# Unread products on TensorE in the pauses ahead of four stages

**Trace summary.** How to read it: one execution, slowest core, us unless ns; L and a number is a source line. 1 busy time by engine, 2 the same in 40 slices (tenths; PEclk the granted TensorE clock), 3 DMA queues, 4 the chain that set the end, 5 groups by cost and what they waited for, 6 DMA issues and landing times. The chain is left out here.

```text
span 937.3 us, 12755 instructions
## 1 busy us (share of the span) xinstructions
PE 742.0 (79%) x3168; PEld 545.0 (58%) x3169; DVE 436.3 (47%) x1069; ACT 373.2 (40%) x798; POOL 302.0 (32%) x473
## 2 busy tenths in 40 slices
PE   3688899899974399999345898899887938999970
PEld 3575667667653156666233787787766723666640
DVE  3627687777752222222234467676754441222213
ACT  2456567786741112222142553565344311222210
POOL 2125466676662750000124245334521220000005
PEclk9679799999996589999776999999998967999995
DMA  6690511111010711111100000000000020111115
GB/s 195 210 353 3 182 46 57 57 57 38 31 57 11 226 45 45 45 43 42 39 12 12 12 12 23 12 17 17 23 12 1 12 68 28 45 45 45 45 43 176
DMA packets 42173, 57.14 MB, mean 61 GB/s; under 512 B 6665, under 2 KB 32785, under 8 KB 42129
## 3 DMA queue, kind: packets, MB, share of 16 engines
q1 hardware_dynamic: 25776, 35.35, 11.4%
q0 software_dynamic: 4512, 12.61, 4.4%
q10 hardware_dynamic: 11840, 8.68, 3.0%
HBM read 39.39 MB, written 17.24 MB: 60 GB/s over the span
## 5 line engine op out<-in xcount | busy, mean ns | idle before, releaser
L1432 DVE TENSOR_TENSOR f_h<-f_sg,f_b 128x512 f32<-128x512 f32 x42 | 28.9, 688 | 147.0 <-PE f_b L1391 147.0
L1624 PE MATMUL gb<-g_x1nT,g_up_W 128*128 128x256 f32 x384 | 89.6, 391 | 6.0 <-ACT g_x1nT L1720 6.0
L1391 PE MATMUL f_b<-gate,f_xT 128*128 x168 | 89.6, 659 | 3.3 <-ACT f_xT L1412 2.2
L1624 PEld LDWEIGHTS gb<-g_x1nT,g_up_W 128*128 128x128 f32 x384 | 73.9, 196 | 17.8 <-ACT g_x1nT L1720 5.7
L1391 PE MATMUL f_b<-up,f_xT 128*128 x168 | 82.6, 616 | 0.0
L1406 PE MATMUL f_b<-down,f_hT 128*128 x336 | 79.7, 380 | 1.9 <-DVE f_hT L1434 1.9
L1406 PEld LDWEIGHTS f_b<-down,f_hT 128*128 128x128 f32 x336 | 60.6, 190 | 8.8 <-issue 2.4
L933 DVE SCALAR_TENSOR_TENSOR mb<-xpre,conv_w,mb 128x256 f32<-128x256 f32 x144 | 59.8, 481 | 9.6 <-ACT mb L741 9.5
L2128 POOL DMA_INDIRECT gx<-slots_out,pos_i x16 | 15.4, 963 | 144.7 <-DMA slots_out<-f_y 140.1
L1417 ACT ACTIVATE f_sg<-f_b 128x512 f32<-128x512 f32 x42 | 25.1, 597 | 88.8 <-PE f_b L1391 88.8
L1434 DVE COPY f_hT<-f_b 128x512 f32<-128x512 f32 x42 | 29.0, 691 | 67.1 <-PE f_b L1398 67.1
(11 more groups left out here) (340 smaller groups left out, 1541.8 us busy)
## 6 DMA issues: line engine op xcount, KB each, us to landing
down<-csd SPq DMA_DIRECT2D x16, 512.0 KB, 3.8
f_xin<-slots_in SPq DMA_DIRECT2D x46, 128.0 KB, 2.0
slots_out<-f_y ACTq DMA_DIRECT2D x42, 128.0 KB, 1.7
gate<-in_L_ffn_gate_w_dram SPq DMA_DIRECT2D x1, 4096.0 KB, 14.5
up<-in_L_ffn_up_w_dram SPq DMA_DIRECT2D x1, 4096.0 KB, 16.6
slots_out<-zeros SPq DMA_DIRECT2D x1, 3200.0 KB, 14.1
down<-in_L_ffn_down_w_dram SPq DMA_DIRECT2D x1, 3072.0 KB, 15.7
x<-in_L_attn_a_u_dram ACTq DMA_DIRECT2D x4, 512.0 KB, 5.7
```

Source lines behind the costliest of these rows:

```text
L1391: last = pe.matmul(bank[:, :], xT[:, k, :], w[name][:, bass.ds(ex, 1), k, :].rearrange("p a f -> p (a f)"), start=(k == 0), stop=(k == KD ...
L1432: v.tensor_tensor(h[:, :], sg[:, :], b[2][:, :], ALU.mult).then_inc(h_done, 1)
L1624: last = pe.matmul(up_banks[f % 3][:, half * ST:(half + 1) * ST], w[name][:, k, f * P:(f + 1) * P], x1nT[:, k, :], start=(k == 0), stop=(k ...
```

**Starting point.**

| what | value |
|---|---|
| time, median of 3 (lowest, highest) | 936.6 us (935.89, 937.04) |
| profiled execution, its time and span | 939.08 us, 937.3 us |
| TensorE (PE) busy | 742.0 us, 79% of the span, 3168 instructions |
| VectorE, ScalarE, GpSimd busy | 47%, 40%, 32% |
| block 1, last router: PE idle before R1 / before R3 | 6.55 us (291.2 to 297.7) / 2.18 us |
| block 2: all engines enter / first data to PE / second tile's data | 311.9 / 317.9 / 327.9 us |
| block 3: PE idle ahead of the second pair | 14.67 us (to 498.8) |
| granted clock 285.0-287.5, 290.0-292.5, 292.5-295.0, 295.0-297.5 | 0.50, 0.76, 0.92, 0.50 |
| granted clock 455.0-457.5, 457.5-460.0, 460.0-475.0, 477.5-480.0, 480.0-482.5 | 1.00, 0.69, 0.50, 0.72, 1.00 |
| granted clock 722.5-727.5, 727.5-730.0, 730.0-732.5 (PE resumed at 722.9) | 0.50, 0.88, 1.00 |

**Reference program.**

```python
x = x + attn_a(layernorm(x))   # Mamba-like: projection, conv, chunked state scan
x = x + ffn(layernorm(x))      # 8 experts, each token goes to its best one
x = x + attn_b(layernorm(x))   # Griffin-like: two projections, conv, gated scan, MLP
x = x + ffn(layernorm(x))      # the same experts again

def ffn(x):
    route = sigmoid(x @ router_w); e = argmax(route)
    return max(route) * ((silu(x @ gate_w[e]) * (x @ up_w[e])) @ down_w[e])
```

**Patch.** A helper issues n matmuls of the identity (128x128) with a moving operand of 512 f32 columns into a bank that nothing reads before it is written anew. It is called at the end of block 1 (6 ahead of R1, 3 ahead of R3), at the start of both expert blocks (8), and in block 3 ahead of the first pair (16), between A1 and A2 of the first pair (6) and behind that A2 (14). No other engine's program changes.

```diff
+def keep_busy(pe, n, bank, c, moving):
+
+    for _ in range(n):
+        pe.matmul(bank[:, :], c["ident"][:, :], moving, start=True, stop=True)
...
         def pe_end(pe):
-            R["pe"][2](pe, NS - 2)
-            for piece in R["pe"]:
-                piece(pe, NS - 1)
+            R1, R2, R3 = R["pe"]
+            spare = winT[:, 0, 0:512]
+            R3(pe, NS - 2)
+            keep_busy(pe, 6, b[5], c, spare)
+            R1(pe, NS - 1)
+            R2(pe, NS - 1)
+            keep_busy(pe, 3, b[5], c, spare)
+            R3(pe, NS - 1)
             pe_group(pe)
...
                 for s in w["loaded"][1:]:
                     pe.wait_ge(s, 16)
+                keep_busy(pe, 8, b[5], c, w["gate"][:, 0, 0, :])
                 pe_x(pe, 0)
                 tiles(pe, pe_up, pe_down)
...
             def _(pe):
-                program(pe, all_of(pe_A0, pe_A1), pe_A2, pe_body, pe_end)
+                spare = w["left_W"][:, :, :].rearrange("p k f -> p (k f)")
+                busy = lambda n: lambda e, s, q: keep_busy(e, n, b[3], c, spare)
+                busy(16)(pe, 0, 0)
+                program(pe, all_of(pe_A0, pe_A1, lambda e, s, q: busy(6 * (1 - s))(e, s, q)), all_of(pe_A2, busy(14)), pe_body,
+                        pe_end)
```

**Predicted.** TensorE was taken to set the pace where the change acts, only after each stage has started. From 936.6, +3.5 +1.5 -2.5 -1.3 gave 937.8, plus 0.4 us for clock drops in later short pauses: 938.2 us, range 933.5 to 943.

**After the run.** Slower: a run takes 0.69% more time than it did.

With the products the kernel takes 939.77 us (median of 8 runs, 934.75 to 943.77) against 935.7 us for the kernel before in the same comparison (8 runs, 930.61 to 937.64): ratio 1.0069, 95% interval 1.0036 to 1.0102, or 6.5 us more, between 3.4 and 9.5. The profiled executions do not show the loss as a whole: 936.7 us of span after, 937.3 us before.

The account below looks back on a forecast made before the run.

Parts of the forecast that it names:

- Price of a product: Each unread product takes 0.94 us at full clock, 1.89 at half; clock rises after 5 to 8 us; sixteen need 18.
- The rival: Clock rises within 2 us; blocks 2, 3, 4 each lose 1.5 us less; time 933.7 us; chance of faster 0.24.
- What block 3 wins back: Block 3, second pair: full clock wins 3 us in projections, 1.5 us behind them, against gates 8 us late; net +3.5 us.
- Block 2: Experts: lateness partly hidden by the second tile's load wait; that tile at full clock gives 3 us; net -2.5 us.
- Block 4: Experts: eight products take about 10.2 us, 6.5 us late; full clock gives 5 us back; net +1.5 us.
- End of block 1: Six products (5.6 us) fit the 6.55 us pause; router work at full clock saves 1.3 us: -1.3 us.

**Why the prediction was right in its direction and short in its size.**

The main cause of the loss: the unread products outlast the pauses that they were put into, and TensorE works its instructions in order, so the real work stands behind them. This is shown for block 3. Sixteen take 16.4 us in a pause of 11.0 us; the first pair's transposes start 5.2 us late, and six more products between projections and gates outlast theirs too. From the block's entry to the gates of its second pair the kernel after takes 65.8 us against 60.4. With nothing but the sixteen cut to nine and the six left out, and no products in other blocks, that stretch took 58.1 us and the kernel was faster than the one before (929.2 us against 933.9, ratio 0.9954, 0.9927 to 0.9981); with sixteen put back it took 63.1 us and the kernel was slower again (1.0035, 1.0004 to 1.0067). What full clock is worth and what it costs to wait for it are separated there: the first pair's work ran at full clock in both.

Block 3 is only part of the loss. Its products alone made the kernel 3.2 us slower (0.9 to 5.4), and all the others without them 4.1 us (1.7 to 6.6). In the expert blocks of the kernel after eight products took 9.1 to 9.2 us where the first data came 5.9 us (block 2) and 3.7 us (block 4) after entry, so there too they outlast the pause, and with products in these blocks alone the kernel was 2.1 us slower (-0.1 to 4.5). No run cut them to what fits, so there the cause is read from the traces and not shown by an experiment.

The forecast was 938.2 us, 1.6 us above the 936.6 it started from, with slower the likeliest of three outcomes at 0.44. Measured was +6.5 us (3.4 to 9.5), four times as much; that 938.2 lies so near 939.8 is partly luck, as it started 0.9 us above this comparison's median and the medians differ less than the ratio says. The forecast had block 3 at +3.5 us, with which its whole time agrees (3.2, 0.9 to 5.4), and everything else together at -2.3 us, which the whole times contradict (+4.1). Step by step:

- **Price of a product** (0.94 us at full clock, 1.89 us at half; 5 to 8 us until the clock rises; 18 us for sixteen). High by a tenth: sixteen took 16.4 us, since records follow each other every 0.43 us (12.18 us for 28), and the clock rose after 4.8 us. The lateness was 5.2 us at the first transposes instead of 7, and 5.7 us at the gates instead of 8. By its own price eight take 10.7 us, not the 10.2 it names; they took 9.1. The rival, a rise within 2 us, did not happen, but its end times did, by the lower price: sixteen products done 16.2 us after entry and eight after 9.2. The 933.7 us that it gave for them did not come.
- **What block 3 wins back** (4.5 us at the second pair, which was to meet full clock). This step failed: right_W took 3.61 us there, nearly all at half clock. From the second pair's transposes to its gates the kernel before took 21.5 us and the kernel after 21.2. Right_W, left_W and out_W did gain 1.6 us (8.1 to 6.5 us from transposes to out_W), not 3. But the pause of 3.45 us behind out_W stayed, the clock fell in it, and the transposes and up_W behind it lost 1.4 us, where 1.5 us more were to be won. In all four traces with fourteen products the clock fell in that pause, in the four without them it fell in it once, and behind it, for a shorter time, three times; from transposes to gates the four with them took 20.9 to 21.5 us, the four without 21.4 to 21.9. To these gates block 3 cost 5.3 us, not 3.5; 6.0 us in the run with its products alone.
- **Block 2** (-2.5 us, a gain). The gain did not come: +1.2 us over the traces, less than the spread among kernels that don't differ there (21.4 to 24.6 us without products). The wait for the second tile's load was seen; that the clock falls just behind that wait was not. With products in the expert blocks alone the second tile's gate took 3.78 us, as ever; the full-clock tile just waited 3.2 us for the load.
- **Block 4** (+1.5 us: 6.5 us late, 5 won back). Right within a wide spread: the kernel after was 5.5 us late and won 5.0 back against the kernel before, +0.5 us; over all traces it is +1.7 us. The first down starts 20.3 us after entry in all three traces with products, 16.4 to 19.8 us in the five without.
- **End of block 1** (-1.3 us). The traces agree: -1.1 us; here the six products fit. Whole times don't show it: the kernel with products in blocks 1, 2 and 4 was at 1.0044, that with products in 2 and 4 alone at 1.0023, a difference of less than the intervals' half width.

Summed, the stretches give 5.3 + 1.2 + 1.7 - 1.1 = 7.1 us, within the interval, but they leave out the rest of block 3. The runs with parts agree less well with them: block 3's products alone cost 0.9 to 5.4 us in whole times where its trace shows 6.0, and all the others together 1.7 to 6.6 us where the stretches sum to 1.8. Both parts cost time by themselves; how the 6.5 us divide between them to a microsecond stays open, and so does what the six cost in the whole time. In the traces they cost 2.7 us (10.05 us from transposes to gates with them, 7.33 us without); with the six and without them the whole times are alike (1.0034 and 1.0035).

The single profiled executions hid all this. The one of the kernel before took 32.7 us between two successive out_W products late in block 3, where the one after took 31.0: one up_W there took 7.13 us against 5.45, and no product of the change is near. With that, the two differ by 2.6 us in favour of the kernel after between the second pair's gates and the entry of block 4, and by 1.4 us more in blocks 1 and 2 where no product stands. Over the whole of block 3 the kernel after took 314.6 us and the one before 311.8. The kernel without products in block 3 but with those of the other blocks, the same code there as the kernel before, took 309.1. So one trace against another puts the cost of block 3 anywhere from 2.8 to 5.4 us. The kernel with nine and fourteen took 307.0 us there, 4.8 us less than the kernel before, near the 4.3 us of its whole time.

**What to carry to other kernels.**

Filler on an in-order engine is worth at most the slow part of the work behind it, about 2 us per start here, and costs every microsecond by which it outlasts the pause: count what fits between entry and data at the measured price, and leave a margin (nine products fitted an 11.0 us pause with 0.5 to 1.2 us to spare). Then follow the clock to the next pause that the work has anyway: if it falls there, what was won before it is given back. And where the clock falls and rises at other places from run to run, compare stretches over several traces, not two spans, and hold their sum against whole times of kernels that have one part each.

**What the runs showed of the hardware.**

The same instructions meet another clock from run to run. Nine products from the same start took 9.97 us in one kernel and 10.66 us in another; pauses of 2.21 and 2.22 us at the same place were followed once by full and once by half clock, with 1.7 us at stake. The Trainium skill, page "TensorE: Matmul & The Clock Gate", section "What's actually happening", says that the number of slow matmuls at the start of a kernel varies between runs of the same kernel. These two kernels, alike up to that place, agree with it at a start in mid-kernel, and the mean granted clock of the kernel before lay between 0.887 and 0.901 over 34 executions.

A well filled run doesn't carry its clock far: after 12.2 us of products at full clock, a pause of 2.65 us and 0.66 us of transposes, right_W took 3.61 us of the 3.78 us that it takes at half clock throughout. I had counted on the full clock there. Shorter pauses preceded a fall elsewhere: in the kernel before, the clock fell late in block 3 behind pauses of 1.38 and 0.69 us with 0.66 us of transposes between them (0.66 granted from 700.0 to 702.5), and up_W took 7.13 us instead of 5.45.

Why it fell there isn't settled. The slow up_W stood in three of the four traces without the fourteen products and in none of the four with them. Those three are just the traces in which the clock held through the 3.45 us pause behind the first out_W, some 190 us earlier; in the five in which it fell in that pause, the late up_W ran at full clock. So a fall at one place and a fall at the other exclude each other in all eight traces, one of which, with no product in block 3, is on the side of the four. That the one makes the other was not tested.
